# Splitting softmax probabilities before transposing them, with the transposes moved from the PE array to DMA, in a fused Perceiver block

### Which function is being tuned?

```python
x = x + xattn(_layernorm(x), ctx_768, ...)     # x (32, 32, 256), ctx (32, 257, 192)
x = x + attn(_layernorm(x), ...)
x = x + ffn(_layernorm(x), ...)

def xattn(x, context, ...):
    q = (x @ Wq).reshape(B, N, HEADS, hd).transpose(0, 2, 1, 3)
    k = (context @ Wk).reshape(B, M, HEADS, hd).transpose(0, 2, 1, 3)
    v = (context @ Wv).reshape(B, M, HEADS, hd).transpose(0, 2, 1, 3)
    scores = jnp.einsum('bhid,bhjd->bhij', q, k) * hd ** -0.5
    attn = jax.nn.softmax(scores, axis=-1)
    out = jnp.einsum('bhij,bhjd->bhid', attn, v)
    return out.transpose(0, 2, 1, 3).reshape(B, N, DIM) @ Wo
```

### Which lines change?

Split in f16 first, transpose by DMA.

`prob` is split into its f16 high and low parts where it lies, in SBUF with the queries on the partitions. One DMA per pair of groups, issued by SyncE, then transposes both parts (128 partitions x 1,024 f16, 256 KB) into `p_t`, from which `attend` reads its operands. `p_pt` and the PE transposes are gone, the split of a pair stands in other slots, both pairs are attended in one slot, and the loop is written out. Three f32 tiles share the room of loaded weights that are no longer needed.

```diff
 def run_steps(engine, step):
-    for t in range(3):
-        step(t)
-    with engine.Fori(3, T - 1) as t:
-        step(t, True)
-    for t in range(T - 1, T + 3):
+    for t in range(T + 3):
         step(t)
...
-        p_hi = sb("p_hi", [P, 2, 4, P], F16)
-        p_lo = sb("p_lo", [P, 2, 4, P], F16)
+        p_16 = sb("p_16", [P, 2, 2, 2, 2 * MF], F16)
+        p_t = sb("p_t", [P, 2, 2, 2, 4, P], F16)
...
+            def transpose_probs(t, b, pair):
+
+                n, par = 4 * t + b, b % 2
+                sp.wait_ge(sem(f"p_lo{pair}_ready"), n + 1)
+                need(sp, sem("pv_done"), 2 * (n - 2) + 1 + pair)
+                sp.dma_start_transpose(p_t[:, par, pair, :, :, :].rearrange("p x k n -> p (x k) n"),
+                                       p_16[:, par, pair, :, :].rearrange("p x n -> p (x n)")
+                                       ).then_inc(sem(f"pt_in{par}{pair}"), 16)
...
+                    if t + 1 < T and (t > 0 or b > 1):
+                        load_context(t + 1, b)
+                    if before:
+                        transpose_probs(*before, 1)
+                    if t + 1 < T:
                         load_mask(t + 1, b)
+                    if now:
+                        transpose_probs(*now, 0)
...
-            def probs_transposed(t, b, pair):
...
             def attend(t, b, pair):
 
                 n, par = 4 * t + b, b % 2
-                pe.wait_ge(sem(f"p_hi{pair}_ready"), n + 1)
-                pe.wait_ge(sem(f"p_lo{pair}_ready"), n + 1)
+                pe.wait_ge(sem(f"pt_in{par}{pair}"), 16 * (2 * t + b // 2 + 1))
...
-                    if part == 0 and before2:
-                        attend(*before2, 1)
-                    if part == 1 and before:
-                        probs_transposed(*before, 0)
...
-                    if part == 3 and before:
-                        probs_transposed(*before, 1)
...
                     if part == 4 and before:
                         attend(*before, 0)
+                        attend(*before, 1)
...
             def probs_high(t, b, pair):
...
+                act.wait_ge(sem("exp_done"), 4 * n + 2 * pair + 2)
+                need(act, sem(f"pt_in{par}{pair}"), 16 * (2 * t + b // 2))
+                copy(p_16[:, par, pair, 0, :].rearrange("p (i n) -> p i n", i=2), prob[:, par, 2 * pair:2 * pair + 2, 0:MF],
+                     P_UP).then_inc(sem(f"p_hi{pair}_ready"), 1)
...
                     if part == 1 and before:
-                        probs_high(*before, 0)
+                        probs_high(*before, 1)
...
-                    if part == 3 and before:
-                        probs_high(*before, 1)
+                    if part == 3 and now:
+                        probs_high(t, b, 0)
```

More of the change, by code:

```diff
@@ L58 @@
 SLOTS = 5
-PASSED = {}
 PE_PLAN = {0: [("T2", 2)], 2: [("O2", 3)], 4: [("ST", 2)], 5: [("Y", 2)], 6: [("XT", -1)], 7: [("Q", -1)],
@@ L143, in apart @@
         engine.wait_ge(semaphore, value)
-    if any(not isinstance(value, int) for _, value in waits):
-        engine.sem_inc(PASSED[engine], 1)
 def block_kernel(nc, d, out, vl_dram, mask_dram):
@@ L302, in block_kernel @@
         f_rstd = sb("f_rstd", [P, 1])
-        f_xn = sb("f_xn", [P, C])
+        f_xn = qkvff_n[:, 2, :]
         f_hi = sb("f_hi", [P, 2, P], F16)
@@ L308, in block_kernel @@
         h_lo = w1_t[:, 4:8, :].rearrange("p k (i n) -> p (k i) n", i=2)
-        x2b = sb("x2b", [P, C])
-        y_out = sb("y_out", [P, C])
+        x2b = qkvff_n[:, 1, :]
+        y_out = qkvff_n[:, 0, :]
         p_ct = ps("p_ct", [P, 512])
@@ L315, in block_kernel @@
         p_s = [ps("p_s0", [P, 512]), ps("p_s1", [P, 512])]
-        p_pt = ps("p_pt", [P, 512])
         p_o = ps("p_o", [P, 512])
@@ L440, in step @@
                         sp.dma_start(xr[:, :], x_rows[bass.ds((t - 1) * P, P), :]).then_inc(sem("xr_in"), 16)
-                    if inside or t + 1 < T:
-                        if inside or t > 0 or b > 1:
-                            load_context(t + 1, b)
+                    now, before = placed(t, b, 0, inside), placed(t, b, -1, inside)
+                    if t + 1 < T and (t > 0 or b > 1):
[3 more added lines that the diff above has]
+                    if t + 1 < T:
                         load_mask(t + 1, b)
+                    if now:
+                        transpose_probs(*now, 0)
                     if b == 2 and (inside or 0 <= t - 3 < T):
@@ L454, in _ @@
         def _(pe):
-            PASSED[pe] = sem("pe_passed")
             mm = nc.tensor.matmul
@@ L538, in attend @@
                     for j in range(2):
-                        mm(p_o[:, P * g:P * g + P], p_hi[:, pair, 2 * i + j, :], v_s[:, b, j, g, :, :],
+                        mm(p_o[:, P * g:P * g + P], p_t[:, par, pair, 0, 2 * i + j, :], v_s[:, b, j, g, :, :],
                            start=(j == 0), stop=False)
-                        last = mm(p_o[:, P * g:P * g + 64], p_lo[:, pair, 2 * i + j, :], v_s[:, b, j, g, 0, :],
+                        last = mm(p_o[:, P * g:P * g + 64], p_t[:, par, pair, 1, 2 * i + j, :], v_s[:, b, j, g, 0, :],
                                   start=False, stop=(j == 1))
@@ L809, in step @@
                     b, part = slot // SLOTS, slot % SLOTS
-                    now, before, before2, next1, next2 = (placed(t, b, k, inside) for k in (0, -1, -2, 1, 2))
+                    now, before, next1, next2 = (placed(t, b, k, inside) for k in (0, -1, 1, 2))
                     if part == 0 and now:
@@ L865, in exps @@
                 act.wait_ge(sem("masked"), 4 * n + g + 1)
+                if g % 2 == 0:
+                    need(act, sem(f"p_lo{g // 2}_ready"), n - 1)
                 if g == 0:
-                    need(act, sem("pt_done"), 2 * (n - 1))
                     need(act, sem("last_pv_ready"), n - 1)
@@ L1031, in _ @@
         def _(dve):
-            PASSED[dve] = sem("dve_passed")
             v = nc.vector
@@ L1072, in probs_low @@
             def probs_low(t, b, pair):
-                n = 4 * t + b
+                n, par = 4 * t + b, b % 2
                 dve.wait_ge(sem(f"p_hi{pair}_ready"), n + 1)
-                need(dve, sem("pv_done"), 2 * n - 1 + pair)
-                low_part(p_lo[:, pair, :, :], p_pt[:, :].rearrange("p (j n) -> p j n", j=4),
-                         p_hi[:, pair, :, :], P_UP).then_inc(sem(f"p_lo{pair}_ready"), 1)
+                need(dve, sem(f"pt_in{par}{pair}"), 16 * (2 * t + b // 2))
+                low_part(p_16[:, par, pair, 1, :].rearrange("p (i n) -> p i n", i=2), prob[:, par, 2 * pair:2 * pair + 2, 0:MF],
+                         p_16[:, par, pair, 0, :].rearrange("p (i n) -> p i n", i=2), P_UP
+                         ).then_inc(sem(f"p_lo{pair}_ready"), 1)
             def output_taken(t, b):
@@ L1356, in step @@
                     if part == 1 and before:
-                        probs_low(*before, 0)
+                        probs_low(*before, 1)
                     if part == 1 and before2:
@@ L1364, in step @@
                         mask_scores(t, b, 3)
-                    if part == 3 and before:
-                        probs_low(*before, 1)
+                    if part == 3 and now:
+                        probs_low(t, b, 0)
                     if part == 4 and next1:
@@ L1382, in _ @@
         def _(pool):
-            PASSED[pool] = sem("pool_passed")
             g_ = nc.gpsimd
```

### What did one profiled run look like?

How to read it: one execution, slowest core, us unless ns; L and a number is a source line. 1 busy time by engine, 2 the same in 40 slices (tenths; PEclk the granted TensorE clock), 3 DMA queues, 4 the chain that set the end, 5 groups by cost and what they waited for, 6 DMA issues and landing times.

```text
span 447.3 us, 11924 instructions
## 1 busy us (share of the span) xinstructions
PE 370.4 (83%) x3828; PEld 260.2 (58%) x3828; DVE 318.9 (71%) x918; ACT 232.4 (52%) x602; POOL 215.2 (48%) x366
## 2 busy tenths in 40 slices
PE   2968879979899989898999899989999897485555
PEld 1545546656576757575667575766576556354424
DVE  2257987877789688959895989598968896643321
ACT  2157646547455855476557655675567447203102
POOL 2050492436375546555646565555555445346432
PEclk9999679969899999999999999999999999869856
DMA  6297481111111211121112111111110000000000
GB/s 170 67 321 170 107 169 32 32 31 55 32 31 29 55 32 32 43 54 29 29 41 53 29 29 40 45 38 29 25 33 15 1 13 1 15 0 0 14 0 14
DMA packets 41733, 21.88 MB, mean 49 GB/s; under 512 B 21376, under 2 KB 40800, under 8 KB 41696
## 3 DMA queue, kind: packets, MB, share of 16 engines
q1 hardware_dynamic: 41392, 21.15, 18.7%
q10 hardware_dynamic: 304, 0.26, 0.2%
HBM read 20.30 MB, written 1.10 MB: 48 GB/s over the span
## 4 chain that ended last, share of the span: by engine, by line
PE 40%; DVE 17%; issue 16%; ACT 15%; POOL 8%; DMA 1%; DVEq 1%; POOLq 1%; ACTq 1%; SPq 0%
DVE o_raw L1091 4%; ACT w_n L907 3%; DVE k_lo L1037 3%; PE p_kv L492 3%; PE p_kv L496 3%; ACT prob L871 3%; PE p_pt L523 2%; ACT L871 2%; PE p_ct L465 2%; ACT p_hi L847 2%; PE p_kv L494 2%; PE p_kv L495 2%; PE p_kv L493 1%; PE p_r L628 1%; POOL qbd_hi L1431 1%
## 5 line engine op out<-in xcount | busy, mean ns | idle before, releaser
L871 ACT ACTIVATE prob<-sm,neg_max 128x257 f32<-128x257 f32 x128 | 63.8, 505 | 0.1
L1037 DVE SCALAR_TENSOR_TENSOR p_lo<-p_pt,p_hi 128x512 f16<-128x512 f32 x64 | 44.0, 687 | 22.3 <-ACT p_hi L847 22.2
L847 ACT ACTIVATE p_hi<-p_pt 128x512 f16<-128x512 f32 x64 | 38.0, 594 | 36.4 <-PE p_pt L523 36.2
L1069 DVE CUSTOM_DVE_ANT_0 sm<-p_s,mask_b 128x257 f32<-128x257 f32 x128 | 48.9, 419 | 0.3
L523 PE MATMUL p_pt<-ident,prob 128*128 128x128 f32 x256 | 40.3, 281 | 0.9 <-DVE p_lo L1037 0.9
L1091 DVE TENSOR_REDUCE o_raw<-p_o 32x64 f32<-32x128 f32 x128 | 35.8, 279 | 3.0
L847 ACT ACTIVATE v_s<-p_kv 128x512 f16<-128x512 f32 x32 | 19.2, 600 | 35.8 <-PE p_kv L496 35.8
L539 PE MATMUL p_o<-v_s,p_hi 128*128 128x128 f16 x256 | 32.1, 226 | 1.2 <-DVE p_lo L1037 0.7
L1415 POOL TENSOR_TENSOR o_sum<-o_raw,last_pv 128x128 f32<-128x128 f32 x16 | 8.3, 516 | 48.8 <-DVE o_raw L1091 36.6
L1037 DVE SCALAR_TENSOR_TENSOR v_s<-p_kv,v_s 128x512 f16<-128x512 f32 x32 | 22.0, 686 | 13.2 <-ACT v_s L847 12.8
L523 PEld LDWEIGHTS p_pt<-ident,prob 128*128 128x128 f32 x256 | 29.5, 144 | 2.9 <-issue 1.8
(11 more groups left out here) (220 smaller groups left out, 1173.6 us busy)
## 6 DMA issues: line engine op xcount, KB each, us to landing
ctx_s<-in_ctx SPq DMA_DIRECT2D x32, 192.0 KB, 2.9
mask_b<-mask_dram SPq DMA_DIRECT2D x32, 64.2 KB, 3.1
ctx_s<-in_ctx SPq DMA_DIRECT2D x32, 64.0 KB, 2.8
w_n<-in_w SPq DMA_DIRECT2D x2, 1024.0 KB, 10.4
qkvff_n<-in_qkvff SPq DMA_DIRECT2D x1, 1280.0 KB, 6.7
xq<-in_x SPq DMA_DIRECT2D x8, 128.0 KB, 2.7
xr<-in_x SPq DMA_DIRECT2D x8, 128.0 KB, 2.5
out<-y_out SPq DMA_DIRECT2D x8, 128.0 KB, 2.3
```

What stands on the lines that cost most here:

```text
L847: return nc.scalar.activation(o, i, ACT.Copy, scale=scale)
L871: nc.scalar.activation(prob[:, par, g, :], sm[:, g, :], ACT.Exp, bias=neg_max[:, g:g + 1], scale=-1.0, accum_out=sums[:, b, g:g + 1]).then ...
L1037: return v.scalar_tensor_tensor(out=o, in0=x, scalar=scale, in1=high, op0=ALU.mult, op1=ALU.subtract)
L1069: v.tensor_tensor_reduce(sm[:, g, :], p_s[half][:, 0:M], mask_b[:, b, :], -(HD ** -0.5), HUGE, ALU.add, ALU.min, neg_max[:, g:g + 1]).then ...
```

### How fast was the old version?

| what | value |
|---|---|
| time, median of three | 448.73 us |
| span of the profiled execution | 447.3 us |
| PE matmul busy | 370.4 us (83%) |
| VectorE busy | 318.9 us (71%) |
| ScalarE busy | 232.4 us (52%) |
| GpSimd busy | 215.2 us (48%) |
| DMA queue of SyncE | 21.15 MB, 18.7% of 16 engines' time |

### What was predicted before the run?

PE was taken to bound the steady state, then VectorE; half of the 5.53 us of PE transposes in 50 saved some 20 us, the written-out loop perhaps 2 or 3 more, giving 426 us, range 408 to 462.

### What happened to the run time?

The edit cost 5.3% of the run time.

The kernel became slower: 472.41 us, median of four (471.04 to 475.14), against 448.58 us; the ratio is 1.0528, 95% interval 1.0489 to 1.0568. The profiled span is 471.3 us, 24.0 us more than before. Now and then an execution takes over 1.5% longer than the others of its kernel: the medians in this document count every execution, the ratios and their intervals leave the slow ones out.

The account below looks back on a forecast made before the run.

Parts of the forecast that it names:

- the queue has room: SyncE's DMA queue, steady state: share 0.11 to 0.14, so 64 transposes of 256 KB (16.8 MB) were taken to fit.
- The landing: Time for a transposing DMA to land: estimated 3 to 5 us, from 2.9 us for a plain 192 KB load; stays hidden.
- a gap of about 6 us: Pair 1's low part is made some 3 us into the next batch, attended at its end; about 6 us remain.
- The feared way to the slower side: Transposing DMA several times slower than plain: at 10.4 us each, end near 750 us; at 6.5, near 505; slower 0.31.
- its price of 10.4 us on the queue: SyncE queue time per transpose if held like the 1 MB load; two per batch exceed the 11.1 us pace.
- the chance of 0.31 given to slower: Whole kernel: slower 0.31, against faster 0.64 and within 0.2% 0.05.
- The steady gain: Steady state, about 350 us: half of PE's 5.53 us of transposes in 50, 2.8, saved; some 20 us in all.
- 2 or 3 more from the written-out loop: Loop written out: may save 2 or 3 us beyond the some 20 us of the steady state.
- PE's high busy share as its being the limit: Steady state: PE, busy 45.7 us in 50, sets the pace; falls to about 40.1, below VectorE's 41.4, which takes over.
- A smaller term: ScalarE and VectorE split of 128x512 elements, now read from SBUF: no change counted.

### Why was the prediction wrong?

**The main cause was missed: the start.** The change was expected to take about 22 us off 448.6 us, and it added 23.8. Up to the end of the first two batches the changed kernel loses 23.7 us. The new transposes were put on SyncE, which issues its DMAs in the order of its list, and the first one stands behind all start-up loads: the first pair was split by 28.9 us, the last start-up loads were issued until 56.8 us, the transpose at 58.2 us. PE waited 22.9 us in one piece for it, and the other engines ran dry behind PE (VectorE was busy 1.9 us in those 23.2). Before, no product of these first batches waited for anything that far back in the queue (PE's longest wait there was 2.8 us), so its length cost nothing. Holding PE at the same place in the old kernel, with all its PE transposes, took 470.85 us (ratio 1.0437); putting most of the late loads between the first transposes instead of ahead of them took 458.80 us (ratio 1.0199, against 1.0528). The step that failed: the prediction said that the queue has room, from its share of 0.11 to 0.14 in the steady state, and put its cost at nothing; it never asked what stands ahead of the first transpose.

**The landing was right.** 3 to 5 us were estimated for a transposing DMA, to be hidden in a gap of about 6 us. It is 3.1 us at the median, and in the steady state it is hidden in full: with the transposes left out altogether a tile takes 44.1 us, as with them. The feared way to the slower side, a transpose several times slower than a plain load, did not happen; its price of 10.4 us on the queue was also misread, since that is the time to the landing of a 1 MB load, behind which SyncE issued its next DMA after 2.4 us. The kernel got slower by a way that was not named, so the chance of 0.31 given to slower does not speak for the account.

**The steady gain was mis-sized.** Half of the 5.53 us that the PE transposes take in 50 was to come back, about 20 us over the run, and 2 or 3 more from the written-out loop. Measured, the steady stretch of eighteen batches went from 204.6 to 197.8 us: 6.8 us. With nothing but the loop written out, the old kernel takes 200.6 us there, so the loop is the larger part. A tile of 128 rows went from 45.5 to 44.1 us (a batch took 11.4 us before, not the 11.1 that were read), and the loop alone gives 0.9 of those 1.4 us; the moved transposes with their new order of slots are worth some 0.5 us a tile, or 0.6 in 50 us against the 2.8 of the forecast. Even without the start the kernel would not have come near 426 us: with neither a transpose nor a hold it took 448.15 us, against 451.02 for the old kernel on the same chip. Reading PE's high busy share as its being the limit was the second step that failed. With three of four PE transposes dropped and the old slots kept, a tile also fell by only 0.6 us; with 3.2 us taken from VectorE's low part (the f16 rest of the split) it fell by 1.2. The path goes through several engines in turn: the chain of work that ended last, over the whole changed kernel, is 38% PE, 21% VectorE, 15% ScalarE, and 13% time in which an engine waited for nothing that the profile shows. A smaller term was put at nothing: the split, now read from SBUF, was to take as long as before, and VectorE's low parts went from 44.0 to 49.4 us in all, ScalarE's high parts from 38.0 to 40.1.

**The end was not thought of.** In the attention of the last tile the changed kernel loses 5.4 us. The view of busy time for it, before, after the change, without any transposes, and in the old order with one PE transpose of four:

```profile
350.10:389.00 38.90, 30.49 (x375) 21.97 (x371) 28.75 (x85) 20.10 (x53) 19.08 (x29) 0.99 0.03 9
```

```profile
368.60:412.90 44.30, 30.57 (x343) 21.31 (x340) 28.44 (x83) 19.78 (x52) 20.53 (x29) 0.87 0.25 52
```

```profile
347.50:390.90 43.40, 32.22 (x343) 22.01 (x340) 28.51 (x84) 19.79 (x52) 20.56 (x29) 0.84 0.03 8
```

```profile
340.20:381.00 40.80, 30.11 (x354) 21.30 (x348) 28.81 (x85) 20.21 (x53) 19.06 (x29) 0.93 0.03 8
```

Columns: stretch, us, busy time (instructions) of PE, its weight loads, VectorE, ScalarE and GpSimd, then granted clock, DMA share, GB/s. It is not mainly the DMA, since without any transposes the stretch still takes 43.4 us. The granted clock is lower wherever PE has fewer transposes (0.84 to 0.93, against 0.99). In the changed kernel PE ran nothing from 369 to 371 us; then the clock was at 0.50, its lower level, from 371 to 377 us, while PE was busy nearly throughout. Before the change it stayed at 1.00 in that place. Six busy us at half the clock are some 3 us of PE's work (an estimate from these rows). A part comes without the new order of slots: in the old order, with the loop written out, the stretch takes 38.9 us at a clock of 1.00, and 40.8 at 0.93 with three of four PE transposes dropped. How the rest divides between the clock and the new slots stays open.

### What carries over to other kernels?

When an operand moves to a DMA, read the issuing queue's timeline from the start of the program up to the first of these DMAs: what stands ahead of it in the same in-order list is now on the path. Here a queue with a DMA share of 0.11 to 0.14 in the old kernel's steady state issued its first transpose 29 us after the data was ready. A high busy share of an engine doesn't say that its work is on the path; in a pipeline with fixed slots, drop some of it and see what the tile takes before spending a redesign on it.

### What did the runs show of the hardware?

A transposing DMA of 256 KB from SBUF to SBUF landed in 3.1 us at the median, at 1.24 us of issue on SyncE, beside 2.7 us for a plain load of 192 KB. The Trainium skill, Advanced Engine Details and Errata, section X-Bar Transpose (TRN2), says that transposing DMAs on this chip are as fast as regular ones; the trace agrees, as far as landings of about this size go. In the time of the DMA engines the transposes cost more here: in a steady tile the DMA share is 0.45 at 88 GB/s with them and 0.16 at 41 GB/s without, so they take 0.29 for 47 GB/s where the plain transfers take 0.16 for 41; and 1.24 us of issue stand against 0.58 for the plain load of 192 KB.

The low part made from SBUF instead of PSUM took 772 ns in the mean against 687, before and after:

```profile
L1037 DVE SCALAR_TENSOR_TENSOR p_lo<-p_pt,p_hi 128x512 f16<-128x512 f32 x64 | 44.0, 687 | 22.3 <-ACT p_hi L847 22.2
```

```profile
L1022 DVE SCALAR_TENSOR_TENSOR p<-prob,p 128x512 f16<-128x512 f32 x64 | 49.4, 772 | 19.9 <-ACT p L832 19.7
```

Its median is still 687, and its longest is 1,549, or 1,550 without the DMA transposes, so the DMAs are not the cause. Of the 64, 17 take 850 to 1,550 ns. Each of these 17 ran beside a GpSimd instruction, and of the some 25 that ran beside none, none took over 690; but some 20 others ran beside GpSimd instructions too and took 680 to 740. From PSUM, none took over 693 whatever GpSimd did. So what GpSimd does at the same time goes with the long ones; that it causes them is not shown, since no run moved it.

The written-out loop gave 0.9 us per tile with PE busy as long as before (41.59 us in both rows).
